# Third attention, last head: first-bank probabilities on GpSimd and four residual rows on VectorE

**Profiler page.** The page is one execution under the profiler, slowest core; times in us unless marked ns, Lnnn a source line. Parts: engine busy times, 40 slices in busy tenths (PEclk is TensorE's granted clock), DMA queues, the critical chain, the costliest instruction groups (busy, mean ns, idle before and its releaser), DMA issues.

```text
span 1652.6 us, 26369 instructions
## 1 busy us (share of the span) xinstructions
PE 1575.4 (95%) x9718; PEld 1370.3 (83%) x9718; DVE 1072.9 (65%) x1667; ACT 862.6 (52%) x1709; POOL 885.3 (54%) x765
## 2 busy tenths in 40 slices
PE   5889999799999999999999999999999999899998
PEld 3568877688899999988789998879999997778877
DVE  8997727731788888730388885158888888834333
ACT  5864313420788888731277872148888874401100
POOL 4020125135678787643668773367768698632431
PEclk9999999899999999999999999999999999999999
DMA  4000022333111112061233323301211220110112
GB/s 97 20 27 2 26 85 61 128 138 69 32 32 32 32 32 45 20 232 32 63 63 63 66 80 101 84 5 36 59 32 33 51 76 7 58 32 26 51 38 62
DMA packets 37053, 92.07 MB, mean 56 GB/s; under 512 B 6654, under 2 KB 8922, under 8 KB 36293
## 3 DMA queue, kind: packets, MB, share of 16 engines
q1 hardware_dynamic: 36930, 90.45, 20.2%
HBM read 45.86 MB, written 13.85 MB: 36 GB/s over the span
## 4 chain that ended last, share of the span: by engine, by line
PE 83%; DVE 8%; ACT 4%; POOL 3%; issue 2%; DVEq 1%; DMA 0%; SPq 0%; ACTq 0%; POOLq 0%
PE ps L1219 14%; PE ps L1198 13%; PE ps L873 11%; PE ps L874 11%; PE ps L875 11%; PE ps L1183 7%; PE ps L1184 7%; PE ps L1235 1%; ACT F L1460 1%; PE ps L1141 1%; PE ps L1142 1%; PE ps L1112 1%; PE ps L1075 1%; PE ps L1081 1%; ACT R L1477 1%
## 5 line engine op out<-in xcount | busy, mean ns | idle before, releaser
L2183 DVE TENSOR_REDUCE TB<-ps 125x1 f32<-125x1250 f32 (+4 forms) x240 | 299.5, 1262 | 110.5 <-PE ps L1184 88.2
L670 POOL TENSOR_TENSOR w_hi<-w_raw,zero 128x512 fp32r<-128x512 f32 x95 | 105.1, 1107 | 491.9 <-PE ps L875 296.5
L1460 ACT ACTIVATE F<-ps,TB 125x1250 f32<-125x1250 f32 (+4 forms) x240 | 275.8, 1156 | 90.0 <-DVE TB L2183 90.0
L1219 PE MATMUL ps<-R 125*128 125x252 f32 (+1 forms) x2080 | 288.9, 286 | 2.3 <-DVE F L2235 2.3
L2192 DVE TENSOR_TENSOR R<-ps,R 125x500 fp32r<-125x500 f32 (+3 forms) x482 | 275.0, 619 | 13.0 <-ACT R L1477 12.8
L1198 PE MATMUL ps<-ident,F 125*125 125x125 f32 x2040 | 259.9, 275 | 8.1 <-ACT F L1460 7.2
L1477 ACT ACTIVATE R<-ps 125x500 fp32r<-125x500 f32 (+3 forms) x482 | 235.2, 547 | 47.8 <-PE ps L1198 46.5
L1219 PEld LDWEIGHTS ps<-R 125*128 125x128 f32 x2080 | 256.1, 189 | 2.6 <-DVE R L2192 1.6
L1198 PEld LDWEIGHTS ps<-ident,F 125*125 125x125 f32 x2040 | 239.4, 189 | 11.6 <-ACT F L1460 11.1
L1183 PE MATMUL ps<-R 128*125 128x512 f32 (+5 forms) x624 | 227.0, 364 | 5.1 <-DVE R L2192 4.1
L873 PE MATMUL ps<-R,w_hi 128*128 128x512 f32 (+3 forms) x576 | 211.1, 367 | 9.5 <-DVE R L2137 4.0
(11 more groups left out here) (232 smaller groups left out, 2590.7 us busy)
## 6 DMA issues: line engine op xcount, KB each, us to landing
R<-F SPq DMA_DIRECT2D x96, 312.5 KB, 5.2
w_raw<-in_weights SPq DMA_DIRECT2D x91, 256.0 KB, 2.6
F<-in_weights SPq DMA_DIRECT2D x3, 1024.0 KB, 9.4
zt_d<-F SPq DMA_DIRECT2D x1, 2500.0 KB, 17.1
F<-zt_d SPq DMA_DIRECT2D x1, 2500.0 KB, 9.2
xt_d<-F SPq DMA_DIRECT2D x4, 625.0 KB, 3.1
qc_d<-F SPq DMA_DIRECT2D x4, 625.0 KB, 6.3
F<-xt_d SPq DMA_DIRECT2D x1, 2500.0 KB, 10.1
```

The source lines that it names most:

```text
L670: return eng.tensor_tensor(to, a, zero[0:to.shape[0], :].to_broadcast(list(to.shape)), ALU.add)
L1219: ins = eng.matmul(ps[:, pair_bank(m), to:to + width], VS[h % 2][:, c, :], probs(K, m, p, offset, width), start=start and p == 0, stop=sto ...
L1460: ins = eng.activation(PW[0:P, n % 2, P * first:P * first + P * blocks], flat(n % 2)[0:P, at:at + P * blocks], ACT.Exp, bias=ngm[0:P, 2 * ...
L2183: ins = eng.tensor_reduce(out=ngm[0:P, 2 * (n % 2) + part:2 * (n % 2) + part + 1], in_=flat(n % 2)[0:P, at:at + P * blocks], op=ALU.max, a ...
```

**Starting point.**

- median of 3 runs: 1653.56 us (1649.48 to 1655.38)
- profiled execution: 1654.38 us, span 1652.6 us, granted TensorE clock 0.988
- busy over the span: PE 95%, DVE 65%, ACT 52%, POOL 54%
- chain that ended last, share: PE 83%, DVE 8%, ACT 4%, POOL 3%
- start to start of the transposes in the chain, head before the last: 1309.27 to 1312.67 us: 3.40 us
- the same, last head: 1351.41 to 1354.94 us: 3.53 us
- PE busy, 1300 to 1320 us / 1376 to 1396 us: 20.00 of 20 us / 18.83 of 20 us
- POOL busy, 1356 to 1376 us / 1402 to 1425 us: 19.50 of 20 us / 22.02 of 23 us

**Computes.**

```python
x = x + _L0_gnn_ref(_layernorm(x), edge_index, ...)          # 1250 x 512
xl = _layernorm(x)                                           # input of the FFN block
...                                                          # spatial and temporal attention
# third attention (cross), 8 heads of width 64, 1250 tokens
att = jax.nn.softmax(jnp.einsum('bthd,bshd->bhts', q, k), axis=-1)
o = jnp.einsum('bhts,bshd->bthd', att, v)
fused = o @ out_w.T + out_b
x = xl + fused                                               # residual
h2 = _ln(x, norm_mlp_w, norm_mlp_b)
x = x + (gelu(h2 @ mlp_w1.T + mlp_b1) @ mlp_w2.T + mlp_b2)
```

**Modification.**

`by_pool` now holds for the last head too, so ScalarE writes the raw first bank there, GpSimd makes both of its parts, and VectorE subtracts for two banks. Residual rows 0 to 3 move from GpSimd to VectorE, one at the end of each of its turns for superblocks 74 to 77; GpSimd prepares rows 4 and 5 after the last head's probabilities and 6 to 9 where it did before.

```diff
-LATE_ROW = 6
+OWN_ROWS, LATE_ROW = 4, 6
...
     def by_pool(self, head):
-        return not self.causal and (self.turn, head) != (2, H - 1)
+        return not self.causal
...
-                    eng.wait_ge(y_norm, i + 1)
+                    eng.wait_ge(y_norm, i + 1 - OWN_ROWS)
...
-                    residual_rows(0, LATE_ROW)
+                    residual_rows(OWN_ROWS, LATE_ROW)
...
-            eng.wait_ge(y_ready, NT)
+            eng.wait_ge(y_ready, NT - OWN_ROWS)
+            eng.wait_ge(ln3.lk, 2 * OWN_ROWS)
             eng.sem_inc(row_free, 1)
...
+            own = Chain(eng, ln3.lk)
+
+            def own_row(i):
+
+                y = YL[0:P, i, :]
+                eng.wait_ge(row_in, 16 * 5)
+                eng.wait_ge(xl_in, 32)
+                own(eng.tensor_scalar(y, XL[0:P, i, :], mr1[0:P, i, 0:1], mr1[0:P, i, 1:2], ALU.subtract, ALU.mult))
+                own(eng.tensor_tensor(y, y, brow[0:P, :], ALU.add))
...
                     if K.broadcast(n) is not None:
                         pair, j, m = K.broadcast(n)
                         normalise(pair, j, pair_bank(m))
+                    if K.turn == 2 and 0 <= n - (K.N - 6) < OWN_ROWS:
+                        own_row(n - (K.N - 6))
...
-            c = Chain(eng, ln3.lk)
-
+            c = own
             def attended(i):
                 y = YL[0:P, i, :]
-                eng.wait_ge(y_ready, i + 1)
+                if i >= OWN_ROWS:
+                    eng.wait_ge(y_ready, i + 1 - OWN_ROWS)
```

**After the run.** Change in run time: +0.55%.

The changed kernel took 1662.77 us (median of 7 runs, 1660.65 to 1663.44), the kernel before beside it 1651.78 us: ratio 1.0055, 95% interval 1.0039 to 1.0071. It is slower. A second measurement on another occasion gave 1.0043 (1.0027 to 1.0060).

What follows compares the result with a forecast made beforehand. TensorE bounds until the last spread of the inverses, then GpSimd's unmoved stretch; with rows delaying the spread 3 us after slack, 1653.6 + 3 = 1656.5 us (+0.18%), range 1651 to 1661.

Steps and rivals of the forecast that it cites:

- What bounds the stretch: After the attention, GpSimd's work from 1380.61 to 1416 us is not moved; only its start shifts the time.
- The gain: Last head: VectorE's subtractions fall from three (1.58 us) to two (1.26 us) per superblock; at most 1.3 us comes back.
- The work of a row: VectorE prepares one residual row in four consecutive superblocks; both operations with their waits estimated at 1.25 us.
- The wait for the load: First row waits for stored rows landing at 1355.6 us; VectorE gets there after its output at about 1354.
- the first row's turn: Last head: the next maximum, before at 1354.97, slips by 1.9 us, and the subtractions freeing score banks behind it.
- each later turn: The next three VectorE turns with a row add about 0.7 to 0.9 us each.
- the 1 us of slack: Some slack was to absorb 1 us of the first maximum's slip and the delay behind it.
- the two engines disturb each other in SBUF: VectorE and GpSimd: row 1.9 us, turn 4.9, end 6.5 us later, 1660 us; chance of slower 0.21.

**Why the prediction was wrong.**

The forecast was 1656.5 us, within 0.3%, range 1651 to 1661; the median was 1662.77 us and the interval of the ratio, 1.0039 to 1.0071, lies wholly above 0.3%. The direction, later, was right; the size was not.

**The main cause.** VectorE's first residual row was put where it has to wait 1.2 us for the stored rows and then meets a GpSimd subtraction of 128x1250, behind which its addition takes 3.24 us instead of 0.69. VectorE's turn there, from one row maximum to the next, became 8.20 us instead of 3.53, and TensorE stood 3.31 us. GpSimd's long stretch after the attention (high and low parts of the closing weights, four residual rows, MLP input), which sets the start of the MLP, began 5.6 us later, counted from the issue of the stored rows' load. With the four rows left out the time was that of before (0.9997); with them two turns later it was 1.0010, not clearly different; with GpSimd kept away from the first two additions it was 1.0022 where the changed kernel had 1.0043 beside it. Of the 5.6 us, keeping GpSimd away gave back 2.2 and putting the rows two turns later 4.5; 1.1 us stay with the rows even there.

**What bounds the stretch: right.** The forecast let only the start of GpSimd's stretch move. It is 35.8 us from its start to TensorE's first MLP product before and after.

**The gain: right and small.** At most 1.3 us was expected from GpSimd making the last head's first bank. With the rows left out, the stretch began 0.6 us earlier than before, and the time did not move measurably. GpSimd's two remaining rows end just as TensorE's spread does, so little more was to be had.

**The work of a row: right.** Estimated at 1.25 us; undisturbed, the two operations took 0.55 and 0.69 us. With the rows two turns later the stretch began 1.1 us later than before.

**The wait for the load: seen.** VectorE was expected to come about 1.6 us too early for the stored rows; it waited 1.18 us, and 1.37 us and 1.65 us in other executions. With the rows two turns later, where no row waits for the load and only the last meets GpSimd (0.98 us for its addition), the stretch began 2.3 us earlier than with the collisions alone taken away.

**The step that failed: the first row's turn.** The forecast let the next maximum slip by 1.9 us, with row 0 at its undisturbed price, and spread 0.7 to 0.9 us over each later turn. Measured, the first turn slipped by 4.67 us and the others by 0.12, 1.00 and 0.32 us. Of the 2.77 us missing in the first turn, 2.55 are the addition held behind GpSimd's subtraction. The later turns cost less than forecast, 1.44 us together instead of 2.1 to 2.7, and of the 1 us of slack that was to absorb a part, given without a reason, at most 0.5 us shows (6.1 us over the four turns, 5.6 at the stretch). The forecast did name as a rival that the two engines disturb each other in SBUF, but as 0.65 us more on every row, not as one operation of VectorE that waits out one of GpSimd. It could have been read before: GpSimd's subtraction, delayed by two first banks of some 2 us each, had to move from 1351.4 us to about 1355.5, and the load lets row 0 go at 1355.6. And the kernel before holds pairs that show the price. VectorE's 125x256 subtraction at 1375.87 us took 1.52 us beside a GpSimd addition, 0.41 us in the changed kernel, where GpSimd had only a one-input normalisation beside it. VectorE's 128x500 subtraction at 1423.69 us took 1.57 us and ended 0.54 us after GpSimd's subtraction of 1423.43 us:

```profile
1423.43 1.29 POOL L685 TENSOR_TENSOR w_lo<-w_raw,w_hi 128x512 fp32r<-128x512 f32 x1
1423.69 1.57 DVE L2333 TENSOR_TENSOR R<-F,R 128x500 fp32r<-128x500 f32 x1 [2.49 <-ACT R L1725]
```

The Trainium skill, "GPSIMD Engine Reference", section "Key points", says that GpSimd shares its SBUF interfaces with VectorE and that VectorE's instructions with two SBUF inputs contend with it. The traces agree: the addition of row 0, both inputs in SBUF, took 3.24 us. VectorE's subtraction with one input in PSUM took its usual 1.25 us for two beside the same kind of GpSimd operation (1354.04 us, GpSimd at 1353.50).

**What stays open.** The two measurements of the changed kernel, 11 and 8 us above before by their medians (the intervals of their ratios overlap), differ by more than their traces, which agree on the last head (56.2 and 56.4 us from the load's issue to GpSimd's stretch). In both, another 1.1 us is lost where the MLP starts, at a granted clock of about half for 5 us or more (0.67 before). That loss also stood in the kernel with later rows and was absent in the one with both operations kept apart; with only GpSimd's subtraction held back it stood in one trace and not in the other. So it is not tied to the change by any run. The wait for the load was only removed together with the collision, never alone.

**What to carry to other kernels.**

Before moving SBUF-only work to VectorE, lay it beside GpSimd's timeline as the change will leave it: an addition that starts behind a long two-input GpSimd operation costs what is left of that operation and, here, 0.55 us, not its own time. A change that moves work on both engines can create such a meeting: here the first banks moved GpSimd's subtraction to where the load let row 0 go. (The rows without the first banks were not run.) Idle time on VectorE in a TensorE-bound loop is worth only what fits in one turn: here 0.5 us of 3.5, so a 1.25 us row costs something wherever it stands, and least where nothing else waits.

**What the runs showed of the hardware.**

Of two operations with two inputs in SBUF each, the one that started second paid. Where GpSimd was first, its 128x1250 subtraction took 2.93 us beside the addition and 2.89 us without (3.15 in the second measurement), while VectorE's addition ended 0.55 us after GpSimd's operation each time: 1360.83 after 1360.28, 1357.54 after 1356.99, and row 1's 1363.85 after 1363.30. GpSimd's next operation in the changed kernel, a cast that met the end of the addition, took 1.07 us instead of 0.60. Where VectorE was first, GpSimd paid: in the kernel before, its addition at 1374.94 us, started 0.22 us into VectorE's 125x1024 subtraction, took 2.17 us instead of 1.29. Both orders follow each other in the changed kernel:

```profile
1381.93 1.29 POOL L726 TENSOR_TENSOR F<-F,brow 125x512 f32<-125x512 f32 x1
1381.94 2.35 DVE L2236 TENSOR_TENSOR w_lo<-TB,w_hi 125x1024 fp32r<-125x1024 f32 x1 [1.12 <-ACT w_hi L1507]
1383.19 3.30 POOL L723 TENSOR_SCALAR F<-F,mr 125x512 f32<-125x512 f32 x1
```

VectorE's subtraction, 1.23 us elsewhere, ended 1.07 us after GpSimd's addition, and GpSimd's normalisation behind it, started while that subtraction still ran, took 3.30 us instead of 2.08. With the rows two turns later the subtraction met only the last 0.26 us of the addition and took 1.34 us; the normalisation again took 3.30.

TensorE's clock fell while it stood still for 3.3 us. Windows of the changed kernel (stretch, length, busy us and count of PE, PEld, DVE, ACT, POOL, granted clock, DMA share, GB/s):

```profile
1352.70:1360.90 8.20, 6.95 (x56) 6.33 (x54) 6.93 (x7) 4.17 (x8) 7.84 (x6) 1.00 0.15 55
1360.90:1365.30 4.40, 2.34 (x9) 2.15 (x10) 4.33 (x7) 1.96 (x4) 1.64 (x2) 0.54 0.01 4
1365.30:1369.80 4.50, 4.50 (x26) 4.32 (x26) 4.37 (x6) 2.66 (x5) 0.00 (x0) 0.69 0.00 0
1369.80:1373.70 3.90, 3.90 (x33) 3.71 (x32) 3.81 (x6) 3.38 (x7) 1.89 (x2) 1.00 0.00 0
```

For about 7 us, from 1361.2 to 1368.0 us, the granted clock was 0.50, that is 1.2 GHz, half of 2.4; the array worked from 1362.96 us on. It cost little here, since VectorE, busy 4.33 of 4.40 and 4.37 of 4.50 us, set the pace of these turns. With both GpSimd operations kept away, TensorE stood 1.14 us at that place and the granted clock stayed at 1.00 from 1350 to 1376 us; the same two turns then took 4.43 and 4.41 us, against 4.43 and 4.53.
